# Self-attention scores from three bf16 parts of query and key, a first stage of 27 slots, and context visits of 3, 3, 3 and 4 key tiles

## The edit

Query and key of self-attention are each split into three bf16 parts (high, middle, low). Eight of the nine products of parts are laid along the 128 rows of the contraction, 16 rows each, by sixteen copies from SBUF to SBUF a batch, so that one bf16 matmul per head and query tile gives the score; the masked copies of the query go. The weights of query and key are stored with their columns in another order. ScalarE makes high and middle parts, VectorE the remainders, GpSimd the low parts. The context visits move to steps 1, 4, 7 and 10, and the chunks to a pattern of three steps. The first stage is interleaved anew: self-attention of batch 0 from slot 0, three sets of fold weights, the rounding of feed-forward weights on GpSimd, copies of the first fold product on VectorE, and the first query with its chunks in slots 21 to 26.

```diff
-PV_AT = {0: ((-1, 10), (-1, 11)), 2: ((-1, 12),), 3: ((0, 0), (0, 1)), 5: ((0, 2), (0, 3)), 7: ((0, 4), (0, 5)), 9: ((0, 6), (0, 7)), 11: ((0, 8), (0, 9))}
+PV_AT = {1: ((-1, 9), (-1, 10), (-1, 11), (-1, 12)), 4: ((0, 0), (0, 1), (0, 2)), 7: ((0, 3), (0, 4), (0, 5)), 10: ((0, 6), (0, 7), (0, 8))}
-CHUNK_PLAN = {1: (0, 0, 2), 2: (1, 1, 2), 3: (1, 1, 2), 4: (1, 1, 1), 5: (1, 1, 2), 6: (1, 1, 0), 7: (1, 1, 2), 8: (1, 1, 1), 9: (1, 1, 2), 10: (1, 1, 0)}
+CHUNK_PLAN = {1: (0, 0, 2), 2: (1, 1, 1), 3: (1, 1, 1), 4: (1, 1, 2), 5: (1, 1, 1), 6: (1, 1, 1), 7: (1, 1, 2), 8: (1, 1, 1), 9: (1, 1, 1), 10: (1, 1, 2)}
+TERMS = ((0, 0), (0, 1), (1, 0), (1, 1), (0, 2), (2, 0), (1, 2), (2, 1))
-S_AT = (10, 12, 14, 16, 17, 19, 21, 22, 24, 26, 27, 29)
+S_AT = (11, 13, 14, 16, 17, 19, 21, 22, 24, 26, 27, 29)
-A_FIRST = 12
-SLOTS = A_FIRST + 22
+SLOTS = 27
+FOLD_SETS = 3
+FOLD_DVE = 6
+FIRST_QUERIES = 21
+FIRST_CHUNKS = {22 + n: range(7 * n, min(7 * n + 7, NPC)) for n in range(5)}
...
+            def spread(b):
+
+                sp.wait_ge(side_full[A_BANK["s11"]], a_at(b - 1, "s11"))
+                sp.wait_ge(side_full[D_BANK["dn1"]], d_at(b - 3, "dn1"))
+                for part, ready in ((0, kq_high), (1, kq_mid), (2, kq_low)):
+                    for n, (wide, parts) in enumerate(((kx, k_part), (qx, q_part))):
+                        sp.wait_ge(ready, at(ready, b, n + 1))
+                        for r, term in enumerate(TERMS):
+                            if term[1 - n] == part:
+                                sp.dma_start(wide[HD * r:HD * (r + 1), :, :], parts[part]).then_inc(kq_spread, 16)
...
-            def mask_q(b):
-
-                pool.wait_ge(side_out[A_BANK["qT"]], a_at(b, "qT"))
-                pool.wait_ge(side_full[A_BANK["s11"]], a_at(b - 1, "s11"))
-                pool.wait_ge(side_full[D_BANK["dn1"]], d_at(b - 3, "dn1"))
-                pool.tensor_tensor(qm[:, 8:16, :], qTs[:, :].unsqueeze(1).to_broadcast([P, 8, S]),
-                                   headcol[:, :].unsqueeze(2).to_broadcast([P, 8, S]), ALU.mult).then_inc(qm_ready, 1)
+            def low_parts(b):
+                for n, (left, parts) in enumerate(((k_left, k_part), (q_left, q_part))):
+                    pool.wait_ge(kq_mid, at(kq_mid, b, n + 1))
+                    pool.tensor_tensor(parts[2], left, parts[1], ALU.subtract).then_inc(kq_low, 1)
...
-                    pe.matmul(o[:, j * w:(j + 1) * w], qm[:, h, qt * P:(qt + 1) * P], kTs[:, h // 8, 0:w], start=True, stop=False)
+                    u = h % 8 * KT + h // 8
+                    pe.matmul(o[:, j * w:(j + 1) * w], qx[:, u, qt * P:(qt + 1) * P], kx[:, u, 0:w], start=True, stop=False)
                     ins = pe.matmul(o[:, (j + 1) * w - P:(j + 1) * w], identb[:, :], causal[:, :], start=False, stop=True)
...
             for s in range(SLOTS):
-                if s < FOLD_STAGES * (NH // 2):
-                    fold(*divmod(s, FOLD_STAGES))
+                for name in FIRST_PE.get(s, ()):
+                    a_side(0, 0, name)
+                if s == FIRST_QUERIES:
+                    pe.wait_ge(fold_mne, 2)
+                    pe.wait_ge(ffw_te, 12)
+                    query_proj(0, 0, 0)
+                if s in FIRST_CHUNKS:
+                    pe.wait_ge(rows_set, 1)
+                    pe.wait_ge(fold_a2e, 14)
+                    for c in FIRST_CHUNKS[s]:
+                        chunk(0, 0, 0, c)
+                for hp, stage in FOLD_AT.get(s, ()):
+                    fold(hp, stage)
                 if s in FF_TOT_AT:
                     ff_total(FF_TOT_AT[s])
                 if s in FF_T_AT:
                     ff_transposes(FF_T_AT[s])
-                if s == A_FIRST:
-                    pe.wait_ge(ffw_te, 12)
-                for name in FIRST_PE.get(s, ()):
-                    a_side(0, 0, name)
+            max_rows(0, 0)
             pe.wait_ge(fold_mne, NH // 2)
-            query_proj(0, 0, 0)
-            pe.wait_ge(rows_set, 1)
-            for c in range(NPC):
-                chunk(0, 0, 0, c)
-            max_rows(0, 0)
```

More of the change, by code:

```diff
@@ L135 @@
 A_DVE_FIRST = plan(**{f"r{n}": S_AT[n] + 2 for n in range(GROUPS)})
-A_DVE = plan(lna=0, **{f"m{n}": S_AT[n] for n in range(GROUPS)}, k0=33, k1=33, op=34, k2=35, k3=35)
+A_DVE = plan(lna=0, kq=4, **{f"m{n}": S_AT[n] for n in range(GROUPS)}, k0=33, k1=33, op=34, k2=35, k3=35)
 D_DVE = plan(out=9, lnf=14, u0=40, u1=41, hs0=42, u2=43, u3=44, hs1=45, dn0=47, dn1=50)
-A_POOL = plan(lna=0, mask=8, **{f"n{n}": S_AT[n] + 2 for n in range(GROUPS)}, lnb=35)
+A_POOL = plan(lna=0, parts=6, **{f"n{n}": S_AT[n] + 2 for n in range(GROUPS)}, lnb=35)
@@ L139 @@
 D_POOL = plan(lnf=10, xq=16, h0=43, h1=46)
[L141 to L153, removed]
+FIRST_PE = {0: ["x1T", "kq"], 2: ["v"]}
@@ new lines @@
+FIRST_ACT = {0: ["x1", "x1T", "kq"], 1: ["parts"], 2: ["v"], 4: ["e0"]}
+FIRST_DVE = {0: ["lna"], 1: ["kq"], 4: ["m0"]}
+for _n in range(GROUPS + 2):
+    for _places in (FIRST_PE, FIRST_ACT, FIRST_DVE):
+        _places.setdefault(4 + _n, [])
+    if _n >= 5 and _n % 3 == 2:
+        FIRST_PE[4 + _n].append(f"pv{(_n - 5) // 3}")
+        FIRST_ACT[4 + _n].append(f"pv{(_n - 5) // 3}")
+    if _n >= 2:
+        FIRST_PE[4 + _n].append(f"t{_n - 2}")
+        FIRST_ACT[4 + _n].append(f"t{_n - 2}")
+    if _n < GROUPS:
+        FIRST_PE[4 + _n].append(f"s{_n}")
+        FIRST_ACT[4 + _n] += [f"e{_n}"] if _n else []
+        FIRST_DVE[4 + _n] += ([f"r{_n - 1}"] if _n else []) + ([f"m{_n}"] if _n else [])
@@ new lines @@
+FIRST_DVE[16] += ["r11", "k0"]
+FIRST_DVE[17] += ["k1"]
+FIRST_DVE |= {18: ["k2"], 19: ["op", "k3"]}
+FIRST_PE[16] += ["k0"]
+FIRST_ACT[16] += ["k0"]
+FIRST_PE[17] += ["k1"]
+FIRST_ACT[17] += ["k1"]
+FIRST_PE |= {18: ["pv3", "k2"], 19: ["op", "k3"], 20: ["x2T"]}
+FIRST_ACT |= {18: ["pv3", "k2"], 19: ["x2", "k3"], 20: ["x2T"]}
+SLOTS = 27
+FOLD_SETS = 3
+FOLD_AT = {}
+for _n in range(NH // 2):
+    for _after, _stages in ((1, (1,)), (3, (0, 2)), (5, (3,))):
+        for _stage in _stages:
+            FOLD_AT.setdefault(3 * _n + _after, []).append((_n, _stage))
@@ new lines @@
+FOLD_DVE = 6
+FIRST_QUERIES = 21
+FIRST_CHUNKS = {22 + n: range(7 * n, min(7 * n + 7, NPC)) for n in range(5)}
+FF_TOT_AT = {6: 0, 11: 1, 16: 2}
+FF_T_AT = {8: 0, 13: 1, 18: 2}
+FF_DVE_AT = {5: [(0, "sum")], 6: [(0, "scale")], 10: [(1, "sum")], 11: [(1, "scale")], 15: [(2, "sum")], 16: [(2, "scale")]}
+A_FIRST_PE = [name for s in range(SLOTS) for name in FIRST_PE.get(s, ())]
+A_FIRST_POOL = ["lna", "parts", "n0", "n1", "n2", "f00", "n3", "f01", "n4", "rope0", "n5", "rope1", "n6", "rope2", "n7", "f10", "n8", "f11", "rope3", *(f"n{_n}" for _n in range(9, GROUPS)), "f20", "f21", "lnb"]
@@ L312, in decoder @@
         f_room = ctxT[:, :, :].rearrange("p c s -> p (c s)")
[L313 to L324, removed]
+        f_set = [(probs[:, 0, :], probs[:, 1, 0:256], probs[:, 1, 256:768], probs[:, 1, 768:832], probs[0:R, 1, 832:960]),
+                 (probs[:, 2, :], probs[:, 3, 0:256], probs[:, 3, 256:768], probs[:, 3, 768:832], probs[0:R, 3, 832:960])]
@@ new lines, in decoder @@
+        f_x2, f_xn3 = (v[:, :, :].rearrange("p t d -> p (t d)") for v in (x2, xn3))
+        f_set.append((f_room[:, 0:1024], f_x2[:, 0:256], f_xn3, f_x2[:, 256:320], f_x2[0:R, 320:448]))
+        f_wq = [[w[:, 256 * a:256 * a + 256] for a in range(2)] for w, _, _, _, _ in f_set]
+        f_a2 = [w[0:R, 0:512] for w, _, _, _, _ in f_set]
+        f_kcq = [[w[:, 512 + 192 * a:704 + 192 * a] for a in range(2)] for w, _, _, _, _ in f_set]
+        f_kckv = [[(w[:, 896 + 64 * a:960 + 64 * a]) for a in range(2)] for w, _, _, _, _ in f_set]
@@ L325, in decoder @@
+        f_wqr = [[w[:, 128 * a:128 * a + 128].rearrange("p (t r) -> p t r", t=2) for a in range(2)] for _, w, _, _, _ in f_set]
+        f_wo = [[w[:, 256 * a:256 * a + 256].rearrange("p (t k) -> p t k", t=2) for a in range(2)] for _, _, w, _, _ in f_set]
+        f_woT = [w.rearrange("p (a n) -> p a n", a=2) for _, _, w, _, _ in f_set]
+        f_wkr = [w for _, _, _, w, _ in f_set]
+        f_wkrT = [w for _, _, _, _, w in f_set]
+        f_a1 = [x_in[1], x1[1]]
         small_w = {n: ps[i][:, :].rearrange("p (t n) -> p t n", t=2) for i, n in ((0, "wq"), (1, "wk"))}
@@ L327, in decoder @@
         small_wo = acc[1][:, :].rearrange("p (t h d) -> p t h d", t=2, h=NH)
-        ff_w = [hb[0], hb[1]]
+        ff_w = [probs[:, 4, :], probs[:, 5, :]]
+        ff_q = [f_room[:, 1024 + 512 * i:1536 + 512 * i].bitcast(BF16) for i in range(2)]
         x_loaded, kv_loaded, out_stored = sem("x_loaded", 16), sem("kv_loaded", 32), sem("out_stored", 16)
@@ L335, in decoder @@
         wt_full, wt_out = sem("wt_full"), sem("wt_out")
-        fold_loaded = [sem("fold_loaded0"), sem("fold_loaded1")]
+        fold_loaded = [sem(f"fold_loaded{i}") for i in range(3)]
         fold_t, fold_te = sem("fold_t"), sem("fold_te")
@@ L465, in fold_loads @@
             def fold_loads(hp):
-                fs = hp % 2
-                if hp >= 2:
```

(132 more changed lines are left out.)

149 lines of the change are left out of this document (52 added, 97 removed).

## What the kernel has to compute

```python
x = x + _L0_attn_ref(_layernorm(x, axis=-1), ...)       # causal self-attention, head width 16
x = x + _L0_xattn_ref(_layernorm(x, axis=-1), ctx_512, ...)  # 1601 keys
x = x + _L0_ffn_ref(_layernorm(x, axis=-1), ...)        # quantised weights and activations, width 1024

# self-attention
scores = jnp.einsum('bqhd,bkhd->bhqk', q, k) / np.sqrt(HEAD_DIM).astype(np.float32)
scores = jnp.where(causal, scores, -jnp.inf)
att = jax.nn.softmax(scores, axis=-1)
out = jnp.einsum('bhqk,bkhd->bqhd', att, v).reshape(B, S, HIDDEN)

# cross-attention on latent keys of width 64
kv_rope = kv_c * cos[None] + _rotate_half(kv_c) * sin[None]
q_big = jnp.einsum('bshk,hkq->bshq', q_hk, w_kc_q)
q_r = jnp.einsum('bshq,hqr->bhsr', q_big, W_qr)
k_r = jnp.einsum('bld,hdr->bhlr', kv_rope, W_kr)
attn = jax.nn.softmax(jnp.einsum('bhsr,bhlr->bhsl', q_r, k_r), axis=-1)
ctx_c = jnp.einsum('bhsl,bld->bhsd', attn, kv_rope)
out = jnp.einsum('bhsd,hkd->bshk', ctx_c, w_kc_kv).reshape(b, s, H * K) @ Wo.T
```

## The kernel as it stood

| | |
|---|---|
| time, median of 3 | 1683.32 us (1681.89 to 1685.53) |
| profiled execution, its own time | 1685.9 us, span 1684.2 us |
| mean granted TensorE clock | 0.983 |
| TensorE busy | 1597.0 us (95%), weight loads 978.0 us |
| GpSimd, VectorE, ScalarE busy | 1093.3, 971.6, 886.3 us |
| chain that ended last | TensorE 73%, issue 13%, ScalarE 6%, GpSimd 4%, VectorE 2% |

### One profiled run, no edit

How to read it: one execution, slowest core, us unless ns; L and a number is a source line. 1 busy time by engine, 2 the same in 40 slices (tenths; PEclk the granted TensorE clock), 3 DMA queues, 4 the chain that set the end, 5 groups by cost and what they waited for, 6 DMA issues and landing times.

```text
span 1684.2 us, 23878 instructions
## 1 busy us (share of the span) xinstructions
PE 1597.0 (95%) x7919; PEld 978.0 (58%) x7934; DVE 971.6 (58%) x1861; ACT 886.3 (53%) x1998; POOL 1093.3 (65%) x1000
## 2 busy tenths in 40 slices
PE   5888999999999999999999999999999999999996
PEld 3554556656665656566665656656665666556543
DVE  5214565655567565666567465665557565675645
ACT  2552456554655456555555456555556455554463
POOL 3120586668766786568766786568767686676772
PEclk9897899999999999999999999999999999999998
DMA  7320000000000000000000000000000000000000
GB/s 176 92 61 1 0 8 1 24 7 8 7 23 14 7 7 9 16 14 7 7 23 7 14 8 1 23 14 7 7 23 7 14 7 1 7 14 7 14 7 13
DMA packets 59029, 29.88 MB, mean 18 GB/s; under 512 B 39324, under 2 KB 54684, under 8 KB 58908
## 3 DMA queue, kind: packets, MB, share of 16 engines
q1 hardware_dynamic: 58908, 28.36, 6.3%
HBM read 25.86 MB, written 2.22 MB: 17 GB/s over the span
## 4 chain that ended last, share of the span: by engine, by line
PE 73%; issue 13%; ACT 6%; POOL 4%; DVE 2%; DMA 1%; SPq 0%; ACTq 0%; POOLq 0%
PE p_pv L1555 19%; PE p_mx L1528 10%; PE p_sc L1545 10%; PE p_sc L1546 8%; PE p_side L1368 6%; PE p_side L1469 3%; PE p_mx L1517 3%; ACT ps L769 2%; POOL acc L652 2%; PE p_side L1377 2%; PE p_side L1406 2%; PE p_side L1437 1%; ACT probs L905 1%; PE p_mx L1564 1%; PE p_side L1386 1%
## 5 line engine op out<-in xcount | busy, mean ns | idle before, releaser
L1159 DVE TENSOR_REDUCE pmax<-p_mx 128x1 f32<-128x402 f32 x1024 | 546.7, 571 | 316.8 <-PE p_mx L1528 305.0
L652 POOL TENSOR_TENSOR acc<-acc,probs 128x512 f32<-128x512 f32 x512 | 639.8, 1278 | 91.3 <-ACT probs L905 90.1
L905 ACT ACTIVATE probs<-p_sc 128x512 f32<-128x512 f32 (+1 forms) x832 | 468.9, 597 | 408.3 <-PE p_sc L1546 407.3
L1555 PE MATMUL p_pv<-probs,kv 128*64 128x512 f32 (+1 forms) x1664 | 406.4, 606 | 0.0
L1545 PE MATMUL p_sc<-Q,K 128*128 128x512 f32 (+1 forms) x832 | 372.0, 447 | 3.6 <-ACT probs L905 2.4
L1528 PE MATMUL p_mx<-K,Q 128*128 128x402 f32 x1024 | 334.5, 371 | 6.1 <-ACT sums L745 2.4
L1546 PE MATMUL p_sc<-Q,K 128*128 128x512 f32 (+1 forms) x832 | 328.8, 395 | 0.0
L1528 PEld LDWEIGHTS p_mx<-K,Q 128*128 128x128 f32 x1024 | 182.1, 190 | 173.5 <-issue 117.3
L621 POOL TENSOR_TENSOR ps<-ps,s_inv 128x512 f32<-128x512 f32 x96 | 119.7, 1247 | 133.6 <-DVE s_inv L1068 133.1
L1555 PEld LDWEIGHTS p_pv<-probs,kv 128*64 128x64 f32 (+1 forms) x1664 | 99.6, 136 | 182.8 <-issue 130.9
L1545 PEld LDWEIGHTS p_sc<-Q,K 128*128 128x128 f32 (+1 forms) x832 | 153.8, 185 | 74.2 <-ACT probs L905 23.1
(11 more groups left out here) (270 smaller groups left out, 1699.3 us busy)
## 6 DMA issues: line engine op xcount, KB each, us to landing
sums<-r_dram SPq DMA_DIRECT2D x62, 128.0 KB, 2.9
kv_in<-in_ctx_dram SPq DMA_DIRECT2D x8, 384.0 KB
x_in<-in_x_dram SPq DMA_DIRECT2D x8, 256.0 KB, 3.4
out_dram<-xn SPq DMA_DIRECT2D x7, 256.0 KB, 2.2
qm<-in_L_ffn_w_gate_dram SPq DMA_DIRECT2D x2, 512.0 KB, 4.6
probs<-in_L_xattn_Wq_dram SPq DMA_DIRECT2D x8, 128.0 KB, 2.2
probs<-in_L_xattn_Wo_dram SPq DMA_DIRECT2D x8, 128.0 KB, 2.4
ctxT<-in_L_xattn_Wq_dram SPq DMA_DIRECT2D x8, 128.0 KB, 2.2
```

The lines of the kernel that those rows point to most:

```text
L652: pool.tensor_tensor(a[:, cs], a[:, cs], probs[:, slot(b, q, t), cs], ALU.add).then_inc(add_pool[s], 1)
L905: act.activation(probs[0:m, slot(b, q, t), s * QC:(s + 1) * QC], p_sc[0:m, s, :], ACT.Exp).then_inc(p_ready[s], 1)
L1159: dve.tensor_reduce(pmax[q % 2][:, c // 4, c % 4:c % 4 + 1], m_bank("mx", b, q, c)[:, 0:CH], AX.X, ALU.max).then_inc(m_out[M_BANK["mx", b, ...
L1555: ins = pe.matmul(p_pv[s * DC:(s + 1) * DC, :], kv[bp][0:m, t, 0:DC], probs[0:m, slot(b, q, t), s * QC:(s + 1) * QC], start=t == 0, stop=t ...
```

## Forecast, written ahead of the run

The prediction took TensorE to bound the kernel, busy for 1597 of 1684 us. From 1683 us it subtracted 78 us for the loop and 30 us for the first stage, giving 1575 us, 8 in 10 between 1530 and 1620.

## On the chip

Run time went down by 3.8%.

The changed kernel takes 1620.32 us (median of 4 runs, 1617.78 to 1625.73) against 1683.45 us before (the three times of the table above and one more); the ratio is 0.9623, 95% interval 0.961 to 0.9636. It is 63 us faster; the sum forecast 108 us. The measured time lies 0.3 us above the upper end of the stated range, 1530 to 1620 us. Each trace shows one execution, and that of the changed kernel is the slowest of its four, 1625.73 us.

The account below looks back on a forecast made before the run.

Parts of the forecast that it names:

- 78 us for the loop: Main loop: 32 bf16 matmuls replace 64 f32 passes a batch; 84 to 112 us over seven batches, counted as 78 us.
- 30 us for the first stage: First stage: first-quarter maxima between the last folds, three fold-weight sets and GpSimd rounding start the main loop about 30 us earlier.
- up to 4 us from the latter: Self-attention in the loop: causal matmuls behind a short matmul may shrink from 0.22 towards 0.075 us, saving 4 us more.
- The fifth to a quarter that the prediction took back: Loop saving of 84 to 112 us, cut because twelve groups still chain through other engines in 18 shorter steps.
- The context visits, nothing forecast: Context matmuls in the loop: fewer, longer visits move the same matmuls, so no gain was counted.
- the serial end: End of the first stage: first query rounded at 156 us, TensorE at a granted clock of 0.69 from 140 to 190 us.
- The strongest way to the other side: Loop: late copies and four-tile visits starving ScalarE cost 4 us a quarter beyond the saving, about 1700 us; chance of slower 0.04.

## Afterwards

### Why the prediction was right in direction and too large

**The main cause.** The change gains 63 us because the self-attention scores need one bf16 pass on TensorE, which bounds the loop, instead of f32 passes. With the scores made in one bf16 part and everything else as before the kernel took 1622.7 us, 61.6 us less; the whole change took 1620.3 us. The trace agrees: from the start of one matmul to the start of the next, a group of two heads took 1.01 us and now takes 0.31 us, a group of four heads with 128 columns 1.25 us (821.04 to 822.29 us) and 0.43 us (791.29 to 791.72 us). A batch has eight of the first and four of the second, 13.1 us and 4.2 us, so seven batches save 62 us.

The Trainium skill, in FP8 and Floating Point Precision (TensorE Precision Notes), says that a true f32 matmul makes four passes through the array. The traces agree: a matmul of 256 columns took 0.44 to 0.49 us in f32 and 0.11 us in bf16.

The sum came to 1575 us, with 1530 to 1620 us as the range; the measured 1620.3 us lies at its very edge. Two terms made the sum, 78 us for the loop and 30 us for the first stage.

**The loop, 78 us forecast.** The loop gained 66.3 us (1470.1 to 1403.8 us). The mechanism was right and the term was mis-sized. The prediction charged the scores with the busy time of their line, 15.2 us a batch, and the causal matmuls behind them with 7.0 us, and hoped for up to 4 us from the latter. Those durations overlap the next matmul. Counted from start to start, scores and causal matmuls of the loop took 95.0 us before, 13.6 us a batch, and 30.4 us after. The causal matmul never cost 0.22 us: it took some 0.05 us in both kernels. So the saving was 9.2 us a batch and not 12 to 16, 64.6 us in seven batches and not 84 to 112. The fifth to a quarter that the prediction took back, for a chain on other engines, hid part of this error: that 78 came so near to 66.3 is in part luck. Waits took little back: with the bf16 scores alone the wait before them stayed at 25.2 us, against 25.1 us before.

The Trainium skill, in TensorE: Matmul & The Clock Gate (Back-to-back issue gap), also prices a matmul by its spacing. For 128 columns it has 81 ns in a stream with weight loads, and a formula for a matmul by itself that gives 56 ns. The traces show eight such starts in 0.43 us, 0.05 to 0.06 us each, with their weight loads: they agree with the formula and not with the larger figure.

**The context visits, nothing forecast.** Alone in the old kernel the new visits and chunk pattern were worth nothing (1685.7 us, ratio 1.0005). Taken out of the changed kernel they cost 21 us (1641.7 us). Both are true, since the three parts bring costs of their own that the visits cover. The copies that spread the parts land too late for a first score group at step 10: with the old visits and the groups at steps 10 and 12 TensorE waited 8.9 us for them, and the kernel took 1634.0 us. With the groups at 11 and 13, as in the change, and the old visits, the last addition of a quarter on VectorE took 3.5 to 4.6 us in six of the seven batches, where the median of its line is 1.22 us, while GpSimd worked without a gap; the query behind it was rounded late, and TensorE waited 12.2 us, in seven waits. After the three longest of them, 2.4 us each, its granted clock fell to half: by an estimate from the clock rows some 8 us of full clock are missing in that loop, and some 2 us in the changed kernel's. In the new plan a visit of four tiles, 3.66 us long at 400.61 us, lies between that query and its first chunk, and the wait is 1.2 us in the whole loop. So 11 us more of wait and up to 6 us of clock make most of the 20 us by which the loop was longer (1423.9 and 1403.8 us); no run took the two apart, or the rest. The visits' own balance is like the one in the old kernel: less in the waits for exponentials (24.0 to 13.1 us) and in the context matmuls (388.8 to 377.7 us from start to start), more in the waits for VectorE's maxima (none to 21.5 us).

**The first stage, 30 us forecast.** This term failed outright: the loop started at 176.7 us and starts at 172.5 to 181.0 us. The step that failed took the serial end, the first query's chunks behind the last folds, for time that interleaving would save. TensorE was already busy for 41 of the 50 us from 140 to 190 us, and for 139 of the first 177 us; 13 of the other 38 us were the wait for the first weights, and interleaving does not remove work. The first query is indeed rounded earlier, at 139.8 to 142.6 us and not at 156.1 us, but the last folds now run between the chunks, and from there to the loop it takes 32.7 to 38.4 us and not 20.6 us.

The new first stage stands unchanged in three traces: the changed kernel, the one with the old visits, and the one with the old visits and the old steps of two score groups. In microseconds, up to the loop's first key tile:

| | loop starts | TensorE busy | TensorE idle | mean granted clock |
|---|---|---|---|---|
| before | 176.7 | 139.0 | 37.7 | 0.87 |
| changed | 181.0 | 136.8 | 44.2 | 0.82 |
| changed, old visits | 176.3 | 130.6 | 45.7 | 0.85 |
| changed, old visits and steps | 172.5 | 128.9 | 43.6 | 0.87 |

The new order has some 7 us more idle time than the old one, and less busy time at the same granted clock (part of it batch 0's scores: with the bf16 scores alone the busy time was 134.2 us, at 0.84). Among the three executions of one and the same stage the idle time hardly moves, and the start follows the granted clock: from 160 to 180 us it was 0.50 in the execution that starts the loop at 181.0 us, and 0.74 in both others. So the half clock moves the loop's start by some 8 us, an estimate from these rows; no run changed it by intent.

What the new order did open was a wait for transfers. All loads and the sixteen copies go through one queue of SyncE. TensorE waited 11.4 us for the copies of batch 0. When batch 0's scores were made from a constant, without them, the kernel took the same time (1622.8 us), since TensorE then waited 13.0 us for the third set of fold weights, which stand behind the copies, the rotary tables and the context in that queue. When these weights were also loaded ahead of the tables, the wait fell to 5.6 us, the idle time before the loop from 45.1 to 36.1 us, and the kernel took 1613.0 us, 9.8 us less; a part of that lies in the loop, which was some 6 us shorter in that execution at a higher granted clock (1.00 against 0.94 and 0.91 in two stretches), so what the wait alone was worth stays open. So the wait for the copies hid a second wait of the same length.

**The warning.** The strongest way to the other side was that the copies land late and the four-tile visits starve ScalarE, for 1700 us. The late copies exist, 8.9 us when the first score group is not moved, but the visits cover the move's cost. ScalarE was not starved: its idle time before the exponentials fell from 408.3 to 355.5 us. It came nowhere near the saving.

### What to carry to other kernels

Price a matmul by the distance from its start to the next start, not by the busy time of its line: here a short matmul behind another was listed with four times what it cost. Before counting on an interleaved order, add up the idle time that it can fill, and look at what stands next in the queue behind the wait that is to go. A change of order that is worth nothing alone can be worth 21 us beside another change, so undo it in the final kernel before it is called useless. One stage's start moved by 8.5 us between executions with its granted clock, so a few microseconds there are no finding; its idle time moved by 2 us and can be compared.

### What the runs showed of the hardware

A VectorE addition of 65 x 1024 f32 from two SBUF tiles took 4.56 us where the median of its line was 1.22 us, while GpSimd worked without a gap from 389 to 402 us; it took 3.5 to 4.6 us at that point of six batches. GpSimd's own pair of multiplications in that stretch took 3.10 us, and 2.09 us in the first stage of the kernel that made batch 0's scores from a constant. GpSimd's unbroken work alone does not bring the long addition: with two score groups moved back GpSimd had no gap from 392.2 to 398.3 us either, the addition inside that stretch took 1.46 us, and GpSimd's additions beside it took 3.08 us in place of 2.12 us. No run took GpSimd's work away, so the link is read from the rows only. The Trainium skill, in SBUF — State Buffer (Terms), says that these two engines share a pair of ports that one of them holds for a whole instruction; the rows fit that, with VectorE held up in the first kernel and GpSimd in the second.

In the loop of the changed kernel with the old visits TensorE's granted clock fell from 2.4 to 1.2 GHz three times, each time about 1 us after a wait of 2.4 us (0.50 from 402 to 411 us behind one of them), and not after the four waits of 1.15 to 1.32 us for the same query. It is one execution; in others the clock fell elsewhere too, as in the changed kernel with 0.96 from 180 to 240 us.

Sixteen copies of 128 KB from SBUF to SBUF are not free in time even where nobody counts them: in the chain of the changed kernel that ended last (start, duration, what) each takes about 0.6 us on the queue that issues it, and the last needed another 9.88 us to land in the first stage, where the core's DMA moved 120 GB/s (29 to 47 us).

```profile
36.42 0.61 SPq L471
37.08 9.88 DMA lent<-attT
```
